# The first routing of each expert layer moved in front of the barrier, and the weight rows written earlier

### What is the reference?

```python
# mixing layers, each on a layer norm of x and added to x:
# 0: project, take the nearest of 1024 codes   1: windowed attention, 8 heads
# 2, 3: products of normalised channels with their squares/ReLUs, and a projection
def experts(x):                       # four of them: E = 8, 8, 16, 8; hidden 128, 64, 128, 128
    xn = layernorm(x)
    probs = softmax(xn @ gate_w + gate_b)
    vals, idx = top_k(probs, 2)       # layers 1 and 2 divide vals by their sum
    cw = zeros(N, E).at[rows, idx].add(vals)
    y = sum(cw[:, e] * (gelu(xn @ W1[e] + b1[e]) @ W2[e] + b2[e]) for e in range(E))
    return x + y                      # layer 2: silu(xn @ w1) * (xn @ w2) in place of the gelu
                                      # layer 1: x + xn + y
```

### What was edited?

The steps of the routing become functions (`ffn_pe_routing` and its like for the other engines) that the convolution in front calls as well. Super 0 of each expert layer is routed among the last pairs of images of that convolution; for layers 0 and 1 the statistics and the norm of super 1 move there too. The layer norm of the routing has buffers of its own (`fstats`, `fmv`, `fxc`, `fxn`). The first statistics of the next convolution run among the last units of an expert layer. The DRAM rows of super sb+1 are written before the last one or two spreads of super sb, and `cwb` has six slots instead of four. `LEADS` gets other numbers, and super 1 a table of its own. Room is made by laying `xa`, `xb` and `z_rest` over buffers of the attention. Some weights' preparation on TensorE and ScalarE moves in front of the last turns of convolution 0. Cut to its core:

```diff
 def c0_pe(pe, nc, m, s):
     turn(PAIRS - 3, 1)
+    prepare_pe(pe, nc, m, s)
     turn(PAIRS - 2, 0, 1)
-    turn(PAIRS - 1, 1, 0)
+    tokens, logits, weights = ffn_pe_routing(pe, m, s, 0)
+    c0_scores(pe, m, s, PAIRS - 1, 0, 1)
+    c0_scores(pe, m, s, PAIRS - 1, 1, 1)
+    pe.wait_ge(s.prepared, 1)
+    tokens(0)
+    c0_scores(pe, m, s, PAIRS - 1, 2, 1)
+    c0_scores(pe, m, s, PAIRS - 1, 3, 1)
+    pe.wait_ge(s.ld_up, 16 * UP_LOADS)
+    logits(0)
+    weights(0)
...
 def c0_dve(dve, nc, m, s):
+    stats, router, combine = ffn_dve_routing(dve, m, s, 0)
+    dve.wait_ge(s.c0_added, 2)
+    stats(0)
     turn(PAIRS - 2, 0, last=True)
     for j in range(PT):
         argmax(PAIRS - 1, j)
+    router(0)
+    combine(0)
+    dve.wait_ge(s.c0_added, 4)
+    stats(1)
...
-SLOTS = 4
+SLOTS = 6
 LEADS = {
-    4: dict(stats=12, scale=10, centre=9, norm=8, tokens=7, logits=6, router=6, exps=5, combine=4, weights=4, back=2, add=1),
+    4: dict(stats=8, scale=7, centre=7, norm=6, tokens=5, logits=5, router=5, exps=4, combine=4, weights=3, back=2, add=1),
...
+SECOND = {
+    4: dict(tokens=0, logits=1, router=1, exps=2, combine=2, weights=3),
+    8: dict(tokens=3, logits=4, router=4, exps=5, combine=5, weights=6),
+    16: dict(tokens=3, logits=4, router=4, exps=5, combine=6, weights=8),
+}
+ROWS_AHEAD = {4: 1, 8: 1, 16: 2}
...
 def ffn_sync(sp, nc, m, s, l):
-    for sb in range(SUPERS):
+    def write(sb):
         sp.wait_ge(s.f_cwt, S0 + sb + 1)
         sp.dma_start(m.rows[l, sb, 0:2 * E, :], m.cwT[0:2 * E, sb % 2, :]).then_inc(s.f_cwo, 16)
-        sp.wait_ge(s.f_cwo, 16 * (S0 + sb + 1))
-        for g in range(G):
-            share(sb * G + g)
+    write(0)
+    for n in range(U):
+        sb, g = divmod(n, G)
+        if g == G - ROWS_AHEAD[G] and sb + 1 < SUPERS:
+            write(sb + 1)
+        if g == 0:
+            sp.wait_ge(s.f_cwo, 16 * (S0 + sb + 1))
+        share(n)
...
 def ffn_pe(pe, nc, m, s, l):
-    if l == 0:
-        pe.wait_ge(s.ld_up, 16 * UP_LOADS)
-        pe.wait_ge(s.prepared, 1)
-    tokens(0)
-    logits(0)
     first(0)
     first(1)
-    if POST[l]:
-        for i in range(2):
-            first(i + 2)
-            down_apart(i)
-        weights(0)
+    if f["gated"]:
+        second(0)
+    for i in range(U):
+        if f["gated"]:
+            second(i + 1)
+        first(i + 2)
+        extras(i)
+        if POST[l]:
             down_apart(i)
...
 def ffn_dve(dve, nc, m, s, l):
-    stats(0)
-    stats(1)
-    router(0)
-    combine(0)
+    if l > 1:
+        stats(1)
...
+    if l + 1 < len(FFN):
+        dve.wait_ge(s.f_added, S0 + 1)
+        if l == 0:
+            c1_stats(dve, m, s, 0)
+            c1_stats(dve, m, s, 1)
+        elif l == 1:
+            c2_stats(dve, m, s, 0)
+        else:
+            c3_stats(dve, m, s, 0)
     add(SUPERS - 2)
     add(SUPERS - 1)
...
 def c1_pe(pe, nc, m, s):
+    turn_tokens, router_logits, turn_weights = ffn_pe_routing(pe, m, s, 1)
+    def also(j):
+        if j == IMAGES - 2:
+            pe.wait_ge(s.c1_mc, IMAGES)
+            turn_tokens(0)
+        elif j == IMAGES - 1:
+            router_logits(0)
+        elif j == IMAGES + 1:
+            turn_weights(0)
...
 def c2_pe(pe, nc, m, s):
-    with pe.Fori(0, PAIRS - 1) as p:
+    with pe.Fori(0, PAIRS - 2) as p:
         turn(p, True)
+    turn_tokens, router_logits, turn_weights = ffn_pe_routing(pe, m, s, 2)
+    turn_tokens(0)
+    turn(PAIRS - 2, True)
+    router_logits(0)
     turn(PAIRS - 1, False)
+    turn_weights(0)
```

More of the change, by code:

```diff
@@ L398, in c0_act @@
         turn(2 * i + 1, 1)
+        if i == PAIRS // 2 - 2:
+            prepare_act(act, nc, m, s)
         turn(2 * i + 2, 0)
+    tokens, exps, weights = ffn_act_routing(act, m, s, 0)
+    tokens(0)
+    exps(0)
+    weights(0)
 def c0_dve_arrive(dve, o, m, s, g, first):
@@ L535, in c0_pool @@
     turn(PAIRS - 2, last=True)
+    scale, centre, norm = ffn_pool_norm(pool, m, s, 0)
+    scale(0)
+    centre(0)
+    norm(0)
     add(PAIRS - 2)
@@ L567, with slot_uses, due @@
 YT_BEFORE = before([0 if post else SUPERS for post in POST])
-USES_BEFORE = before([2 * u // SLOTS if pre else u // SLOTS for u, pre in zip(UNITS, PRE)])
+def slot_uses():
+    used, starts = [0] * SLOTS, []
+    for u, pre in zip(UNITS, PRE):
+        starts.append(tuple(used))
+        for n in range(u):
+            for k in ((2 * (n % 3), 2 * (n % 3) + 1) if pre else (n % SLOTS,)):
+                used[k] += 1
+    return starts
+USES_BEFORE = slot_uses()
 LEADS = {
-    4: dict(stats=12, scale=10, centre=9, norm=8, tokens=7, logits=6, router=6, exps=5, combine=4, weights=4, back=2, add=1),
-    8: dict(stats=17, scale=15, centre=14, norm=13, tokens=10, logits=9, router=8, exps=6, combine=5, weights=5, back=4, add=3),
-    16: dict(stats=32, scale=30, centre=28, norm=26, tokens=16, logits=15, router=14, exps=12, combine=11, back=13, add=12,
-             weights=6),
-}
-def due(G, i, first, *steps):
-    return [(T, step) for T in range(1, SUPERS) for step in steps
-            if T * G - LEADS[G][step] == i or (i == first and T * G - LEADS[G][step] < first)]
+    4: dict(stats=8, scale=7, centre=7, norm=6, tokens=5, logits=5, router=5, exps=4, combine=4, weights=3, back=2, add=1),
+    8: dict(stats=13, scale=12, centre=11, norm=10, tokens=9, logits=8, router=8, exps=6, combine=5, weights=5, back=4, add=3),
+    16: dict(stats=28, scale=27, centre=26, norm=25, tokens=18, logits=17, router=16, exps=14, combine=13, back=12, add=11,
+             weights=8),
+}
+SECOND = {
[3 more added lines that the diff above has]
+}
+def due(G, i, *steps):
+    second = [(1, step) for step in steps if SECOND[G].get(step) == i]
+    return second + [(T, step) for T in range(2, SUPERS) for step in steps if T * G - LEADS[G][step] == i]
+ROWS_AHEAD = {4: 1, 8: 1, 16: 2}
 def slot_use(m, s, l, n, half=0):
     if PRE[l]:
-        k, use = 2 * (n % 2) + half, n // 2
+        k, use = 2 * (n % 3) + half, n // 3
     else:
         k, use = n % SLOTS, n // SLOTS
-    return m.cwb[:, k, :], s.f_slot[k], 32 * (USES_BEFORE[l] + use + 1)
+    return m.cwb[:, k, :], s.f_slot[k], 32 * (USES_BEFORE[l][k] + use + 1)
 def ffn_sync(sp, nc, m, s, l):
@@ L639, in logits, with weights, ffn_pe @@
     def logits(sb):
+        bank = turning_bank(l, sb)
         pe.wait_ge(s.f_xt, S0 + sb + 1)
         for t in range(TQ):
-            ins = pe.matmul(m.ps[:, 7, t * 2 * E:(t + 1) * 2 * E], m.xT[:, sb % 2, t * P:(t + 1) * P], m.wg[l][:, :],
+            ins = pe.matmul(m.ps[:, bank, t * 2 * E:(t + 1) * 2 * E], m.xT[:, sb % 2, t * P:(t + 1) * P], m.wg[l][:, :],
                             start=True, stop=True)
         ins.then_inc(s.f_lps, 1)
+    def weights(sb):
+        pe.wait_ge(s.f_cwd, S0 + sb + 1)
+        if f["gated"] and sb > 1:
+            pe.wait_ge(s.f_added, S0 + sb - 1)
+        bank = turning_bank(l, sb)
+        for t in range(TQ):
+            ins = pe.transpose(m.ps[0:2 * E, bank, t * P:(t + 1) * P], m.cw[:, t * 2 * E:(t + 1) * 2 * E], m.ident[:])
+        ins.then_inc(s.f_cps, 1)
+    return tokens, logits, weights
+def ffn_pe(pe, nc, m, s, l):
+    f, w = FFN[l], WHERE[l]
+    G, U, S0 = GROUPS[l], UNITS[l], SUPERS * l
+    E = f["E"]
+    u0, g0, d0, p0, y0 = UNITS_BEFORE[l], GELU_BEFORE[l], DVE_BEFORE[l], POOL_BEFORE[l], YT_BEFORE[l]
+    tokens, logits, weights = ffn_pe_routing(pe, m, s, l)
     def back(sb, bank, since=None):
@@ L660, in back, with extras @@
         ins.then_inc(s.f_bps, 1)
[L662 to L671, removed]
+    def extras(i):
+        for T, step in due(G, i, "tokens", "logits", "back", "weights"):
             if step == "tokens":
@@ L825, in unit, with extras @@
                     .then_inc(s.f_hid, 1)
-    def extras(i, first_i):
-        for T, step in due(G, i, first_i, "tokens", "exps", "weights"):
+    def extras(i):
+        for T, step in due(G, i, "tokens", "exps", "weights"):
             if step == "tokens":
@@ L834, in extras, with ffn_dve_routing @@
                 weights(T)
-    tokens(0)
     unit(0)
[L838 to L850, removed]
+    unit(1)
+    for i in range(U):
         unit(i + 2)
-        extras(i, first_i)
+        extras(i)
         if not POST[l] and (i + 1) % G == 0:
             outputs(i // G)
-def ffn_dve(dve, nc, m, s, l):
+def ffn_dve_routing(dve, m, s, l):
     f = FFN[l]
-    E, G, U, S0 = f["E"], GROUPS[l], UNITS[l], SUPERS * l
-    u0, g0, d0, p0 = UNITS_BEFORE[l], GELU_BEFORE[l], DVE_BEFORE[l], POOL_BEFORE[l]
+    E, S0 = f["E"], SUPERS * l
     o = m.dve_order
@@ L865, in stats @@
             dve.wait_ge(s.f_xn, S0 + sb)
-        ln_stats(dve, o, m, m.X[:, sb * ST:(sb + 1) * ST, :], ST, s.f_mv)
+        for t in range(ST):
+            ins = dve.bn_stats(m.fstats[:, t, :], m.X[:, sb * ST + t, :])
+        o.then(ins)
+        for t in range(ST):
+            ins = dve.bn_aggr(m.fmv[:, t, :], m.fstats[:, t, :])
+        ins.then_inc(s.f_mv, 1)
     def router(sb):
```

(154 more changed lines are left out.)

133 lines of the change are left out of this document (65 added, 68 removed), and 2 rows, old and new, of the table SEMS.

### What does the profiler show before the change?

How to read it: one execution, slowest core, us unless ns; L and a number is a source line. 1 busy time by engine, 2 the same in 40 slices (tenths; PEclk the granted TensorE clock), 3 DMA queues, 4 the chain that set the end, 5 groups by cost and what they waited for, 6 DMA issues and landing times.

```text
span 1148.4 us, 17924 instructions
## 1 busy us (share of the span) xinstructions
PE 904.1 (79%) x5919; PEld 437.2 (38%) x5919; DVE 584.3 (51%) x1956; ACT 440.4 (38%) x774; POOL 379.0 (33%) x455
## 2 busy tenths in 40 slices
PE   4677746896899999845868995699999967756896
PEld 1222222223566776622226773223233324541221
DVE  6978844543345555344435553456464455334543
ACT  2221134562344444322522222244343334645563
POOL 0334443544333231035231002445434421022443
PEclk9978868996599999966786555799999975766997
DMA  9300002230000000002330000322223300002332
GB/s 177 60 17 9 8 5 94 88 107 11 1 3 2 3 2 2 3 2 92 104 101 0 0 0 0 104 80 80 88 79 89 79 1 1 0 0 66 87 109 75
DMA packets 48776, 52.48 MB, mean 46 GB/s; under 512 B 18918, under 2 KB 27258, under 8 KB 48698
## 3 DMA queue, kind: packets, MB, share of 16 engines
q1 hardware_dynamic: 47674, 50.43, 15.9%
q0 software_dynamic: 1024, 1.05, 0.5%
HBM read 49.75 MB, written 1.70 MB: 45 GB/s over the span
## 4 chain that ended last, share of the span: by engine, by line
PE 59%; DVE 18%; issue 10%; ACT 5%; POOL 4%; DMA 1%; SPq 1%; DVEq 1%; POOLq 1%; ACTq 0%
PE ps L688 17%; PE ps L693 11%; PE ps L1163 4%; DVE best L457 2%; PE ps L328 2%; DVE code L461 2%; PE ps L1446 2%; PE ps L1208 2%; PE ps L1135 2%; PE ps L1158 2%; DVE stats L122 1%; PE ps L1576 1%; PE ps L642 1%; PE ps L1567 1%; PE ps L1419 1%
## 5 line engine op out<-in xcount | busy, mean ns | idle before, releaser
L693 PE MATMUL ps<-work,down 128*64 128x512 f32 x576 | 165.8, 656 | 25.3 <-DVE work L961 11.4
L688 PE MATMUL ps<-xT,wall 64*128 64x512 f32 x576 | 174.6, 690 | 0.9 <-ACT work L824 0.9
L935 DVE TENSOR_TENSOR work<-aq,ps 128x512 f32<-128x512 f32 x128 | 82.2, 683 | 106.1 <-PE ps L688 105.9
L824 ACT ACTIVATE work<-ps,b1t 128x512 f32<-128x512 f32 x160 | 101.0, 683 | 90.0 <-PE ps L688 89.7
L1031 POOL TENSOR_TENSOR work<-xT,cwb 128x512 f32<-128x512 f32 x64 | 81.7, 1277 | 119.2 <-PE ps L688 106.8
L819 ACT ACTIVATE aq<-ps 128x512 f32<-128x512 f32 x128 | 69.5, 594 | 129.1 <-PE ps L688 129.1
L1050 POOL TENSOR_TENSOR work<-work 128x512 f32<-128x512 f32 x56 | 71.2, 1271 | 79.2 <-DVE work L961 78.1
L688 PEld LDWEIGHTS ps<-xT,wall 64*128 64x128 f32 x576 | 54.9, 207 | 103.5 <-issue 100.9
L961 DVE SCALAR_TENSOR_TENSOR work<-ps,b1t,cwb 128x512 f32<-128x512 f32 x64 | 47.4, 749 | 77.9 <-PE ps L693 69.2
L688 PE MATMUL ps<-work,wall 64*128 64x512 f32 x256 | 74.2, 656 | 16.0 <-POOL work L1031 9.2
L693 PEld LDWEIGHTS ps<-work,down 128*64 128x64 f32 x576 | 30.2, 141 | 117.8 <-issue 48.4
(11 more groups left out here) (230 smaller groups left out, 1665.3 us busy)
## 6 DMA issues: line engine op xcount, KB each, us to landing
cwb<-weight_rows SPq DMA_DIRECT2D x320, 128.0 KB, 3.0
wall<-in_L_ffn_w_dram SPq DMA_DIRECT2D x4, 512.0 KB, 10.5
wall<-in_L_ffn_W_dram SPq DMA_DIRECT2D x4, 256.0 KB, 9.3
out_dram<-tokens SPq DMA_DIRECT2D x8, 128.0 KB, 1.7
tokens<-in_x_dram SPq DMA_DIRECT2D x1, 896.0 KB, 5.3
emb<-in_L_conv_emb_dram SPq DMA_DIRECT2D x2, 256.0 KB
down<-in_L_ffn_W_dram SPq DMA_DIRECT2D x2, 256.0 KB
down<-in_L_ffn_w_dram SPq DMA_DIRECT2D x1, 512.0 KB
```

Source lines behind the costliest of these rows:

```text
L688: ins = pe.matmul(m.ps[:, bank + half, :], m.wall[r, at + g * P:at + (g + 1) * P], x[r, :], start=True, stop=True)
L693: ins = pe.matmul(m.ps[half * C:half * C + C, bank, :], m.down[l][:, n % G, :], m.hid[:, n % 3, half, :], start=start, stop=True, skip_gro ...
L824: act.activation(m.hid[:, n % 3, half, :], m.ps[:, 2 * (n % 2) + half, :], ACT.Gelu, bias=bias)\
L935: dve.tensor_tensor(m.hid[:, n % 3, half, :], m.silu[:, n % 2, half, :], m.ps[:, 2 + half, :], ALU.mult)\
```

### How fast was the old version?

| | |
|---|---|
| median, lowest, highest of three runs | 1148.40, 1144.38, 1152.42 us |
| the profiled execution's own time | 1150.19 us |
| its span in the profile | 1148.4 us |
| busy share: PE, DVE, ACT, POOL | 79%, 51%, 38%, 33% |
| chain that ended last: PE, DVE, issue, ACT, POOL | 59%, 18%, 10%, 5%, 4% |

### What did the forecast say?

TensorE was taken to set the pace in steady stretches of the expert layers, super 0's routing chain at their starts. The terms 50 + 15 + 8 - 12 gave about 60 us: 1088 us, range 1062 to 1118.

### Did it help?

New time over old: 0.9696, so faster.

The kernel with the change takes 1113.19 us (median of 10 runs, 1109.37 to 1121.46), against 1150.74 us for the kernel before in the same comparison (10 runs). The ratio is 0.9696, with a 95% interval of 0.966 to 0.9731: 3.0% faster, about 35 us (the two medians lie 37.6 us apart). The profiled execution took 1110.56 us, its span 1108.7.

A forecast was written before the change was run, and what follows sets the result against it.

The forecast's parts named there:

- Idle time at the starts: Four stretches around the expert layers' starts: 60% of TensorE's 84.3 us idle removed, about 50 us.
- Clock at the starts: Same four stretches: a sixth off 88.7 us of matmul time, 15 us, as an unwaiting TensorE gets more clock.
- Seams: Starts of convolutions, first statistics moved forward: some 3 us gained at each of three seams, 8 us.
- Convolutions: Ends of convolutions: moved steps lengthen them, VectorE's router and combine finishing before the barrier; about 3 us each, 12 us.
- the 20 in each that would have undone the gain: Four convolutions: in-order engines stall 20 us each, new leads stall small layers; about 1165 us; slower by over 1%: 0.02.
- Layer 1's stop: Layer 1 may stall once where super 1's row write stands in front of a spread; no size given.

### Why was the prediction right in direction and short in size?

The prediction was 1088 us, from a gain of 60 us: 50 of idle TensorE at the layer starts, 15 of higher clock, 8 at the seams, less 12 for longer convolutions. The time is 1113.19 us, inside the range of 1062 to 1118, at its upper end.

**The main cause.** The gain is the first routing of the expert layers, moved out of the stretch in which nothing else can run. With all four routings put back behind the barrier, and the rest of the change kept, the kernel took 1152.37 us, a ratio of 1.0014 (0.9976 to 1.0053), against 0.9696 with the change. In the profiles the moved routing shortens the four layers by 75.1 us (576.5 to 501.4) and lengthens the four convolutions by 29.6 (564.2 to 593.8).

**Idle time at the starts: right.** Against the kernel before, the layers have 49.0 us less idle TensorE (116.9 to 67.9, their length less TensorE's busy time); 50 was forecast. The four stretches around the starts gave 43.6 of it.

**Clock at the starts: the term that didn't come.** The prediction took 15 us off TensorE's busy time for a higher clock. TensorE is busy 12.7 us less in the layers (446.2 to 433.5), which looks like it and is something else: the routing's own matmuls there fell by 15.1 us (46.0 to 30.9), since a quarter of them now runs in the convolutions, where they take 12.0. All other matmuls of the layers take 402.6 us for 400.2 before (398.2 in a second profile of it), and the units' up and down matmuls have a mean of 690 and 658 ns, for 690 and 656. In three variants of the change that keep the moved routing these other matmuls take 394.3, 395.2 and 404.9 us, so no profile has the 15. The granted clock did rise around three of the starts, to 0.82, 0.76 and 0.91 from 0.67, 0.59 and 0.62, but the layers together got nothing from it that shows: over each of them it was 0.86, 0.70, 0.93 and 0.85 before and 0.90, 0.70, 0.95 and 0.94 with the change. Over the whole kernel TensorE is busy 904.0 us for 904.1. That the 12.7 of the layers comes near 15 is luck, and the same matmuls are paid again in the convolutions, which the sum left out. Between the two profiles the kernel gained 39.7 us, where the terms of the sum give 61: of the 21 missing, 15 are this term, and 6 are idle time, of which the sum took off 46 (50 + 8 - 12) and the change 39.6.

**Seams: the step held only for two of three.** The forecast was 3 us at each of three seams, 8 in all. Convolutions 2 and 3 get their first statistics early, and TensorE's first matmul comes 2.7 us sooner behind each barrier. In front of convolution 1 GpSimd's two norms ran on to 266.4 us, while TensorE and VectorE were through at 262.2, and TensorE's first instruction there had 5.0 us of idle time before it that the drain ended, for 4.3 before the change.

**Convolutions: the term that was mis-sized.** The prediction took 3 us for each, 12 in all, less 8 at the seams. The convolutions are 21.9 us longer, 18 more than the 4 of that sum. Of the 21.9, 12.0 are TensorE's time for the moved matmuls, the other side of the false gain above, and 9.3 are idle. Against the build with all routings back, the moved steps cost 5.9, 6.8, 9.8 and 7.1 us, far from the 20 in each that would have undone the gain; the first of these is more like 10, since that build's execution was already 4.6 us later when it came to that stretch. In convolution 0 the stretch in which they stand grew from 24.6 to 34.9 us. With GpSimd's scale, centre and norm put in front of the four gathers of the last pair but one, and not behind them, that stretch was 29.5 us: TensorE had waited in order for 4.1 us at the transposes of a norm that GpSimd began only behind its gathers, while the scores behind them were ready to go (the search of VectorE that they wait for ended at 148.2 us, and they began at 152.3), and did the first of these at the lower clock, 1.3 us more; VectorE stood 5.3 us for them. The estimate gave each convolution a flat 3 us for VectorE's router and combine; it had no term for the moved matmuls, nor for what each engine's queue puts behind a step that waits. By the Trainium skill, "TensorE: Matmul & The Clock Gate", section "Step-by-step: what each phase is for", matmuls stay in program order and only weight loads are pulled ahead; the trace agrees, with these scores held for 4.1 us.

**Layer 1's stop: named, but given no price.** The prediction said that layer 1 may stall where the row write of super 1 stands in front of a spread. It does: 12.2 us between two units' down matmuls, and 8.7 with the old handling of rows. With four slots and the old order of writes the whole kernel took 1107.39 us, a ratio of 0.9659 (0.9569 to 0.9749), so the six slots and the rows ahead have no part in the gain that shows. The layers with all routings back are 13.4 us longer than before the change, 7.9 of it in layer 1 and 5.8 in layer 2, where super 1 to 3 are routed by new leads; since one layer 1 differed by 5 us between two profiles of the same kernel, the size of this is known only roughly.

**A theory that fell.** That VectorE's order of steps makes the later stops was tried by putting the statistics first. GpSimd was released sooner, TensorE's wait for its weighing fell (13.7 to 5.2 us over the span), the wait for the combined weights rose (21.4 to 30.8), and the time stayed, 1115.45 us. The combine beside GpSimd took 6.4 us in place of 2.2. By the Trainium skill, "SBUF — State Buffer", section "Who interferes with whom", VectorE instructions with two SBUF inputs contend with GpSimd instructions that read SBUF, and the shared port pair is an exclusive lock. The trace agrees for the products and the sum of the combine, which end within 0.1 us of the GpSimd instruction beside them. A `TENSOR_SCALAR` with one tensor input grew as well, from 0.17 to 1.13 us; why isn't shown.

**Open.** Convolution 0 is 4 to 8 us longer than before the change even without a routing in it (160.0 and 161.5 for 153.9 and 156.3). About 2 us of it is a start that three of the builds and one of two profiles of the kernel before share: VectorE's second maximum at 34.8 to 34.9 us and not at 32.6 to 32.8. From there to the last maximum of the sixth pair, six builds with the other edits took 90.5 to 93.7 us, and the kernel before 89.3 both times; from that maximum to the barrier the two without the routing took 33.1 and 34.1 for 32.0. Which of the other edits does this wasn't tried. Nor was it why convolutions 1 to 3 are 4.3, 5.6 and 5.4 us shorter with all routings put back; in convolution 2 that is TensorE's busy time, 85.43 us for 90.56, at a granted clock of 0.58 for 0.55. Nor is it shown what the new leads are worth with the routing moved, since the old ones were never run with it.

### What carries over to other kernels?

A serial chain at the start of a stage is worth moving into the stage in front of it even when that stage is busy: here it brought 75 us in the layers and cost 30 in front of them. Count the moved instructions on both sides, since their time doesn't go away: here TensorE's busy time stayed at 904 us and all of the gain was idle time. Whether a higher granted clock paid is read from the durations of the same instructions before and after, not from the mean clock of a stretch. Price the cost by queue, not by duration: for each inserted step that waits for another engine, ask what stands behind it in the same engine's queue, and put its producer early enough in the producer's queue. Work that one engine does ahead of a barrier can become everybody's wait, as GpSimd's two norms did here.

### What did the runs show of the hardware that was not expected?

VectorE instructions of 0.17 to 0.36 us took 1.13 to 1.43 us beside GpSimd tensor instructions of 1.26 to 1.33 us, each ending with its neighbour, while a `RECIPROCAL` of 0.20 us within a GpSimd instruction of 1.04 us didn't grow. Taking a wait away between these two engines can so cost what it saves.

A high busy share doesn't mean a high clock: in convolution 2 of the kernel before TensorE is busy 90.56 of 101.8 us and its granted clock is 0.55, most of it at the lower level (1.2 GHz), while in layer 2 it is busy 205.69 of 234.6 us at 0.93, most of it at the upper one (2.4 GHz). Each line has the stretch and its length, the busy us of PE, PEld, DVE, ACT and POOL with the number of instructions, the granted clock, the DMA share and GB/s:

```profile
596.50:698.30 101.80, 90.56 (x304) 68.13 (x304) 55.52 (x176) 24.97 (x48) 9.64 (x16) 0.55 0.00 0
698.30:932.90 234.60, 205.69 (x848) 68.42 (x848) 116.67 (x352) 88.46 (x153) 97.24 (x80) 0.93 0.25 73
```
